# Eight row scatters of a pass: in one burst, or one by one behind score units

**Profiler page.** How to read it: one execution, slowest core, us unless ns; L and a number is a source line. 1 busy time by engine, 2 the same in 40 slices (tenths; PEclk the granted TensorE clock), 3 DMA queues, 4 the chain that set the end, 5 groups by cost and what they waited for, 6 DMA issues and landing times. The chain is left out here.

```text
span 2571.3 us, 50804 instructions
## 1 busy us (share of the span) xinstructions
PE 2074.3 (81%) x14166; PEld 1402.1 (55%) x14166; DVE 1594.8 (62%) x6106; ACT 1359.4 (53%) x2893; POOL 869.1 (34%) x937
## 2 busy tenths in 40 slices
PE   6898989898998989949999656767676676599995
PEld 3565656565665656626665444544545454365663
DVE  3677777777777777736555346565656655355552
ACT  4787878787887878715444332323323232154442
POOL 3111111111111111126777613222131313177776
PEclk8888888888888888869999967677777777799998
DMA  5100000000000000036877511101010100477874
GB/s 199 61 18 19 18 19 18 19 15 18 18 18 19 18 15 18 14 112 156 179 175 171 108 29 32 31 27 35 25 37 25 33 25 25 134 155 174 181 178 81
DMA packets 126099, 170.64 MB, mean 66 GB/s; under 512 B 17288, under 2 KB 93968, under 8 KB 125888
## 3 DMA queue, kind: packets, MB, share of 16 engines
q1 hardware_dynamic: 62400, 122.50, 15.1%
q0 software_dynamic: 51968, 37.26, 9.8%
q10 hardware_dynamic: 11520, 8.39, 1.2%
HBM read 111.96 MB, written 56.12 MB: 65 GB/s over the span
## 5 line engine op out<-in xcount | busy, mean ns | idle before, releaser
L1066 ACT ACTIVATE z<-z,nm 128x256 f32<-128x256 f32 x1024 | 440.8, 500 | 113.8 <-DVE nm L1315 113.0
L1315 DVE CUSTOM_DVE_ANT_0 z<-bank_S,big 128x256 f32<-128x256 f32 x1024 | 379.2, 420 | 184.7 <-PE bank_S L1588 130.7
L937 POOL DMA_INDIRECT sent<-rows,slots x256 | 249.2, 973 | 241.1 <-DVE slots L1398 166.1
L1475 DVE SCALAR_TENSOR_TENSOR both<-both,bank_E 128x512 f32<-128x512 f32 (+1 forms) x228 | 155.5, 682 | 229.5 <-ACT both L1136 229.4
L1007 POOL DMA_INDIRECT out_x<-yo,xs x152 | 236.1, 1553 | 119.9 <-ACT yo L1150 43.9
L1007 POOL DMA_INDIRECT x<-yo,xs x152 | 235.4, 1549 | 119.9 <-DMA x<-yo,xs 43.7
L1588 PE MATMUL bank_S<-kx,qx 32*128 32x256 f32 x1024 | 212.0, 367 | 73.6 <-issue 33.2
L922 POOL COPY seen<-seen 128x8 f32<-128x8 f32 x32 | 6.1, 189 | 742.7 <-DVE picked L1282 707.8
L1588 PEld LDWEIGHTS bank_S<-kx,qx 32*128 32x128 f32 x1024 | 129.2, 212 | 159.3 <-issue 91.8
L1669 PE MATMUL bank_E<-xbh,w_gu 128*128 128x512 f32 (+1 forms) x342 | 180.5, 528 | 38.8 <-DMA w_gu<-w_split 26.4
L1136 ACT ACTIVATE both<-bank_E 128x512 f32<-128x512 f32 (+1 forms) x228 | 137.8, 605 | 93.9 <-PE bank_E L1671 90.2
(11 more groups left out here) (214 smaller groups left out, 4408.3 us busy)
## 6 DMA issues: line engine op xcount, KB each, us to landing
w_gu<-w_split SPq DMA_DIRECT2D x76, 704.0 KB, 5.5
xs<-sent SPq DMA_DIRECT2D x76, 264.0 KB, 2.8
w_dn<-w_split SPq DMA_DIRECT2D x76, 192.0 KB, 5.3
w_split<-w_gu SPq DMA_DIRECT2D x7, 704.0 KB, 3.2
both<-in_w_raw SPq DMA_DIRECT2D x8, 544.0 KB, 4.9
xin<-in_x SPq DMA_DIRECT2D x16, 256.0 KB, 2.8
sent<-rows,slots POOLq DMA_INDIRECT x256, 2.3
x<-xo ACTq DMA_DIRECT2D x16, 256.0 KB, 2.3
```

The costliest lines, as they stand in the source:

```text
L937: pool.indirect_dma_start(out=sent, out_offset=bass.IndirectOffsetOnAxis(ap=slots[:, n:n + 1], axis=0), in_=rows[:, k, t, :], in_offset=No ...
L1066: last = act.activation(zt, zt, ACT.Exp, bias=nm[:, n % NM_RING, t:t + 1], scale=-1.0)
L1315: last = dve.tensor_tensor_reduce(z[:, n % Z_RING, t * SEQ:(t + 1) * SEQ], bank[s][:, t * SEQ:(t + 1) * SEQ], bias_a[:, h, P - P * t:P - P ...
L1475: dve.scalar_tensor_tensor(out=a, in0=a, scalar=1.0, in1=in_blocks(q)[0:m, :], op0=ALU.add, op1=ALU.mult).then_inc(ba_ready, 1)
```

**Old kernel.**

| what | value |
|---|---|
| time, median of 3 runs | 2576.91 us (2573.3 to 2583.58) |
| time of the profiled execution | 2573.14 us |
| its span | 2571.3 us |
| TensorE busy | 2074.3 us (81%) |
| VectorE busy | 1594.8 us (62%) |
| ScalarE busy | 1359.4 us (53%) |
| GpSimd busy | 869.1 us (34%) |
| indirect DMA instructions of "place" (L937) | 256, 249.2 us busy, 973 ns each |
| granted TensorE clock, mean | 0.849 of full speed |

**Reference program.**

```python
def _L0_attn_a_ref(hidden_states, Wq, bq, Wk, bk, Wv, bv, rel_bias):
    ...
    scores = jnp.einsum('bqhd,bkhd->bhqk', q, k) / math.sqrt(dh)
    ...
    attn = jax.nn.softmax(scores + bias[None], axis=-1)
    context = jnp.einsum('bhqk,bkhd->bqhd', attn, v).reshape(B, S, D)
    return context

def _L0_ffn_ref(x, sg, su, sd, rg, ru, rd, wr, rb):
    ...
    shared_out = _expert(x, sg, su, sd)
    probs = jax.nn.softmax(x @ wr.T + rb, axis=-1)
    scores, idx = jax.lax.top_k(probs, TOP_K)
    scores = scores / scores.sum(axis=-1, keepdims=True)
    w = jnp.sum(scores[..., None] * jax.nn.one_hot(idx, E_ROUTED, dtype=x.dtype), axis=-2)
    out = shared_out
    for e in range(E_ROUTED):
        out = out + w[..., e:e + 1] * _expert(x, rg[e], ru[e], rd[e])
    return out

x = x + attn_a(_layernorm(x))     # 16 heads of 8, 256 tokens of one sequence, relative bias
x = x + ffn(_layernorm(x))
x = x + attn_b(_layernorm(x))     # attends across the 32 sequences at each position
x = x + ffn(_layernorm(x))
```

**Patch.**

`place` becomes eight steps in the plan, each with an estimate of 1.27 us on GpSimd in place of one of 10.0 us. Step n is to follow the score eviction of unit 16 + 3n // 2 (16, 17, 19, 20, 22, 23, 25, 26) of the attention beside it, in the plan and, in A passes that have a pass beside them, by a semaphore wait of GpSimd. The plan lets the last part of "norm2" depend on the last of the eight. As `order` runs on the new estimates, it may give another order of steps on the other engines as well. B passes have no such wait, and the same eight steps in a row.

```diff
--- before.py
+++ after.py
@@ -168,7 +168,7 @@
 
     "turn2": {"pe": 0.5, "act": 0.5}, "begin": {"dve": 1.0, "pe": 0.1, "pool": 0.7},
     "logits": {"pe": 1.6, "dve": 0.3}, "route": {"dve": 0.6, "act": 0.1}, "twin": {"pool": 1.2},
-    "tally": {"pool": 1.6}, "rank": {"pe": 0.7, "dve": 0.8}, "place": {"pool": 10.0},
+    "tally": {"pool": 1.6}, "rank": {"pe": 0.7, "dve": 0.8}, "place": {"pool": 1.27},
     "gate": {"pe": 0.7, "act": 0.5, "dve": 0.6}, "up": {"pe": 0.7, "dve": 0.6},
     "down": {"pe": 0.9}, "sum": {"act": 0.5}, "end": {"pe": 0.5, "dve": 0.6, "act": 0.1},
 }
@@ -182,6 +182,9 @@
     "experts": {"first": "longest chain", "experts": 1.0, "hand over": 0.1},
 }
 OWN = 0.06
+
+def paced(n):
+    return 16 + 3 * n // 2
 
 def needs_attention(kind, eng, step, n):
 
@@ -238,7 +241,7 @@
     if step == "norm2":
         return [("dve", "norm2", n - 1) if n else ("dve", "context", 2 * GROUPS - 1) if kind == "A"
                 else ("dve", "bout", 0)] \
-            + ([("pe", "turn2", 0), ("pool", "place", 0)] if n == NORM_PARTS - 1 else [])
+            + ([("pe", "turn2", 0), ("pool", "place", 2 * TOK - 1)] if n == NORM_PARTS - 1 else [])
 
 def needs_experts(eng, step, n):
 
@@ -257,7 +260,7 @@
     if step == "rank":
         return [("pool", "tally", 0)] if eng == "pe" else [("pe", "rank", 0)]
     if step == "place":
-        return [("dve", "rank", 0), ("pool", "twin", 0)]
+        return [("dve", "rank", 0), ("pool", "twin", 0), ("dve", "scores", paced(n))]
     if step == "begin":
         return {"pe": [("dve", "begin", 0)], "dve": [("act", "turn2", 0)], "pool": []}[eng]
     if step == "gate":
@@ -335,7 +338,8 @@
 def steps_experts():
 
     out = [("turn2", 0), ("begin", 0), ("logits", 0)]
-    out += [("route", n) for n in range(ROUTE_PARTS)] + [("twin", 0), ("tally", 0), ("rank", 0), ("place", 0)]
+    out += [("route", n) for n in range(ROUTE_PARTS)] + [("twin", 0), ("tally", 0), ("rank", 0)]
+    out += [("place", n) for n in range(2 * TOK)]
     for i in range(FT):
         out += [("gate", i), ("up", i), ("down", i)]
     return out + [("sum", 0), ("end", 0)]
@@ -927,16 +931,18 @@
                                            ).then_inc(tallied, 1)
                 elif step == "place":
 
-                    pool.wait_ge(routed, p.count(same(1), 1))
-                    pool.wait_ge(slots_ready, p.count(same(1), 1))
-                    pool.wait_ge(twinned, p.count(same(2), 2))
-                    alone(pool)
-                    for t in range(TOK):
-                        for k in range(2):
-                            n = 2 * t + k
-                            pool.indirect_dma_start(
-                                out=sent, out_offset=bass.IndirectOffsetOnAxis(ap=slots[:, n:n + 1], axis=0),
-                                in_=rows[:, k, t, :], in_offset=None).then_inc(scattered, 16)
+                    if n == 0:
+                        pool.wait_ge(routed, p.count(same(1), 1))
+                        pool.wait_ge(slots_ready, p.count(same(1), 1))
+                        pool.wait_ge(twinned, p.count(same(2), 2))
+                        alone(pool)
+                    if p.kind == "A" and p.next(1):
+
+                        pool.wait_ge(emptied[f"S{paced(n) % 2}"], use(p.next(1), f"S{paced(n) % 2}", paced(n) // 2))
+                        alone(pool)
+                    pool.indirect_dma_start(
+                        out=sent, out_offset=bass.IndirectOffsetOnAxis(ap=slots[:, n:n + 1], axis=0),
+                        in_=rows[:, n % 2, n // 2, :], in_offset=None).then_inc(scattered, 16)
 
             first = Pass("A", 0)
             keep(first)
```

**Estimate beforehand.** The prediction took ordinary work, not the scatters, to bind the A passes. Scatter moves and reordering added 0 us, so 2576.9 + 0 = about 2576 us; it predicted 2575 us, range 2555 to 2596.

**After the run.** Slower: a run takes 4.0% more time than it did.

| | time, median | lowest to highest | ratio to before, 95% interval |
|---|---|---|---|
| before | 2572.29 us (10 runs) | 2564.06 to 2583.58 | |
| after | 2676.41 us (10 runs) | 2668.82 to 2681.46 | 1.040 (1.038 to 1.0419) |

The account below looks back on a forecast made before the run.

Parts of the forecast that it names:

- The burst harms nobody, so spacing it gains nothing: A passes: score instructions on VectorE run no slower in a way worth removing during the scatter burst; units there take 1.22 us.
- The pace hardly binds, a scatter moves by 0 to 0.5 us: Waits for score units in A passes: most units are done when the burst starts, so scatters move 0 to 0.5 us.
- Rank loses about 9 us of urgency and may come some instructions later: Planned order on TensorE and VectorE: place's estimate falls from 10.0 to 1.27 a step, so routing and rank lose urgency.
- This moves other work by tenths of a microsecond either way, 0 us in the sum: Effect of the later routing and rank on other work: tenths of a microsecond either way, adding 0 to the sum.
- The strongest way to slower: Later rank delays down products and next projections, 1.5 us in each of 14 passes: 2598 us; slower by over 0.5%: chance 0.23.
- The scatters have 16 us of slack before their source is rewritten: End of the scatter burst in an A pass: some 16 us remain before the normalisation that must not overwrite its source ends.
- 2576.9 + 0 = about 2576 us: The prediction's sum for the whole kernel: 2576.9 us plus 0 us from the change.

**Why the planner did it, and the clock.**

`order` calls a step urgent by the longest chain of work that hangs on it in the plan. Worked out from `WORK` and the dependencies, this chain is 13.0 us for rank in the kernel before, nearly all of it through the one place of 10.0 us, and 4.27 us in the changed kernel. The chain of the last unit's score product is 13.75 us in both. The last down product, with the sum, the end, the turn, the projections and the spreads behind it, has a chain of 14.57 us, and this never counted for rank: in the plan only the first down product depends on rank, and the third doesn't depend on the first. So rank had been early thanks to an estimate of the scatters, and not thanks to the work that it really holds up. A plan with the down products linked was not run.

**The change with its steps linked.** One dependency more, in the plan alone.

```diff
     if step == "place":
-        return [("dve", "rank", 0), ("pool", "twin", 0), ("dve", "scores", paced(n))]
+        return [("dve", "rank", 0), ("pool", "twin", 0), ("dve", "scores", paced(n))] \
+            + ([("pool", "place", n - 1)] if n else [])
```

> The changed kernel with one dependency added in the plan alone: step n of place follows step n - 1. The longest chain behind rank then runs through all eight steps again, and the planner puts rank on TensorE behind unit 15 (31 in the changed kernel, 17 in the kernel before). The paced waits and everything that is computed stay. Theory (the unlinked steps took rank's urgency away, and that alone made the order bad): the loss goes, 2560 to 2600 us, ratio 0.995 to 1.011. Rival (the pacing in the plan, which ties the scatters to units 16 to 26, spoils the order by itself): over 2630 us, ratio over 1.022.

Rank's chain is 15.26 us in this plan. It took 2621.46 us, ratio 1.0177 (1.0143 to 1.0211), between the two forecasts. The mean stretch without evictions falls from 24.1 to 14.1 us, so the link mends the boundary, and more than half of the loss comes back: 45 us are left, against the 2576.57 us that the kernel before took beside this run. VectorE's wait for the scatters isn't it:

```profile
  DVE nm L1322: 95.1, 59
...
  DVE rows L1253: 3.9, 1
```

The paced waits held GpSimd 95.1 us here, and nobody waited longer for it than before. The A stage still takes 47 us more than before (last eviction at 1138.4 us); 19 us of this are the stretches (15 x 1.3 us), and some 27 us lie inside the passes, in an order that is neither the old nor the changed one. Which of its moves costs them is open. The plan of the B passes changes too on ScalarE and VectorE, and costs nothing that shows (1477.9 us behind the A stage, 1479.8 us before).

**More products in the stretch.** TensorE's clock falls in every such stretch. Windows of after, all engines (time; busy of PE, PEld, DVE, ACT, POOL; granted clock; DMA):

```profile
464.00:476.00 12.00, 10.69 (x72) 6.10 (x62) 7.33 (x35) 6.32 (x13) 7.54 (x8) 1.00 0.20 63
476.00:480.00 4.00, 2.02 (x9) 1.05 (x9) 3.90 (x11) 1.68 (x3) 0.93 (x2) 1.00 0.05 17
480.00:484.00 4.00, 3.33 (x9) 1.62 (x8) 0.07 (x1) 2.17 (x4) 1.53 (x4) 0.56 0.23 66
...
488.00:500.00 12.00, 11.94 (x40) 7.87 (x40) 6.37 (x34) 7.75 (x18) 0.00 (x0) 0.50 0.01 2
```

After a window in which TensorE was busy 2.02 of 4 us the granted clock goes to half, 1.2 of 2.4 GHz, and in the last row it is there still, with 11.94 of 12 us busy. Up to 480 us, and so for all of the 11.8 us ahead of the first spread, it is 1.00, and so it is ahead of the first spread in all 14 such stretches: the 147 us that these parts cost are not the clock's. It falls behind the stretches of the kernel before as well:

```profile
508.00:512.00 4.00, 1.73 (x6) 1.20 (x7) 0.86 (x5) 0.76 (x2) 1.53 (x4) 0.50 0.26 76
```

Over the A stage the granted clock is 0.83 in after and 0.88 before:

```profile
40.00:1204.00 1164.00, 1031.88 (x6504) 667.05 (x6503) 782.67 (x3810) 822.39 (x1798) 177.88 (x290) 0.83 0.07 21
```

```profile
40.00:1092.00 1052.00, 945.60 (x6499) 630.88 (x6498) 781.43 (x3812) 824.78 (x1796) 184.86 (x298) 0.88 0.07 24
```

The run adds products that nobody reads to the changed kernel, 15 a looped pass (the expectation says 14; the page counts 210 more, in 14 passes). In lines not shown TensorE also waits before two groups of them until the last eviction has emptied their bank; by its place behind the last unit that is over by then.

```diff
+            def idle_product(p, n):
+                if p.kind == "A" and not p.fixed:
+                    for _ in range(n):
+                        pe.matmul(bank["S1"][:, :], select[:, 0, :], select[:, :, :].rearrange("p k c -> p (k c)"),
+                                  start=True, stop=True)
...
+                idle_product(p, {"turn1": 1, "qk": 2 - 2 * n, "v": 1, "spread": 2 if n == 1 else 1}.get(step, 0))
...
+                    idle_product(p, 2)
                     pe.wait_ge(summed, p.count(same(1), 1))
```

> The changed kernel with 14 products of 128x512 more in each looped A pass, on TensorE, whose results nobody reads: 2 before the end step, and 1 or 2 before each of turn, projection, v and spread of the next pass, where TensorE waits in the stretch without score units. They add about 14 x 0.34 = 4.8 us of TensorE work a pass, part of it in time that it would wait. Theory A (the low clock after the stretch is a good part of the loss): the granted clock of the A stage rises from 0.82 towards 0.89 and the time falls by 20 us or more, to under 2656 us. Theory B (the serial chain is the loss and the clock only follows it): the time stays or grows by up to 14 x 3 = 42 us, 2676 to 2718 us, whatever the clock does.

It took 2750.34 us, ratio 1.0659 (1.0616 to 1.0703), 74 us over the changed kernel and more than either theory gave. The A stage and one boundary of it:

```profile
40.00:1270.00 1230.00, 1145.70 (x6680) 715.58 (x6679) 779.32 (x3795) 822.11 (x1789) 178.76 (x290) 0.81 0.06 20
```

```profile
494.00:498.00 4.00, 3.17 (x16) 1.77 (x14) 3.86 (x9) 1.05 (x3) 1.18 (x2) 1.00 0.05 17
498.00:502.00 4.00, 4.00 (x8) 1.86 (x9) 0.90 (x4) 1.73 (x3) 1.53 (x4) 0.62 0.17 50
502.00:506.00 4.00, 4.00 (x8) 1.59 (x7) 0.00 (x0) 1.19 (x2) 0.00 (x0) 0.50 0.05 15
...
522.00:526.00 4.00, 4.00 (x17) 2.89 (x15) 2.11 (x10) 2.52 (x6) 0.00 (x0) 0.50 0.00 0
526.00:530.00 4.00, 4.00 (x38) 2.50 (x36) 2.48 (x16) 2.96 (x8) 0.00 (x0) 0.97 0.00 0
```

The clock did not rise (0.81 against 0.83). It fell among the spreads again, although TensorE was busy 3.17 us of the 4 before and had stood idle for no longer than 0.83 us at a time since 470 us, and was back only in the window from 526 us. So the run doesn't tell what the clock costs: its fall was not prevented. It does tell that what is added in the stretch is paid: TensorE's busy time rose by 118 us over the changed kernel (2278.3 against 2160.2 us) and the time by 74 us, and the mean stretch from 24.1 to 29.0 us, 15 times, which is all of it; the passes between stay at 49.4 us. The expectation priced a product at 0.34 us; in the trace one takes 0.50 us in the median, 0.39 at the least and 0.80 at the most.

**Why the prediction was wrong.**

The main cause of the 104 us is the order of steps that the planner prints for the A passes, not anything that the scatters do: it puts rank, and with it the shared expert's last products, behind the attention's last unit, and the next pass can't start until they are through. With the changed kernel's order and the old burst the kernel took 2678.46 us; with the old order and the new, paced scatters 2572.84 us; the kernel before took 2572.60 us beside them.

- **The burst harms nobody, so spacing it gains nothing.** Right: paced scatters in the old order gave a ratio of 1.000 (0.998 to 1.0021).
- **The pace hardly binds, a scatter moves by 0 to 0.5 us.** About right in the old order, where the waits held GpSimd 9.4 us in 16 waits. In the changed kernel it missed: rank gives the slots so late that the first scatter goes at 466.3 us, behind a last eviction that ends at 464.5 us. There the eight are the same burst as before, merely later.
- **Rank loses about 9 us of urgency and may come some instructions later.** The loss of urgency was right: by the planner's estimates the longest chain behind rank fell from 13.0 to 4.27 us. Its effect was not. The planner takes the step that can start first and uses the longest chain to choose among steps that tie; steps that could start as soon as their engine was free all tie, and the attention's last score product has a chain of 13.75 us. Rank went from behind score unit 17 to behind unit 31, the last, and routing began behind unit 19 instead of 7.
- **This moves other work by tenths of a microsecond either way, 0 us in the sum.** This is the step that failed. Rank shares its bank with the down products, the end of the expert work and the transposes that open the next pass. With rank last, all of these and the projections run in single file when no score unit is left to run beside them, and only then the eight spreads that lay out q and k. The first spread starts 11.8 us after the last eviction in place of 1.3 us, in 14 of 15 stretches between passes: 147 us. In all, the stretch without an eviction grew from 12.9 to 24.1 us in the mean, 15 times; the passes got back 59 of these 169 us, and in the profiled executions the A stage was 110 us longer.
- **The strongest way to slower: rank, the down products and the projections come later, 1.5 us in each of 14 passes, 2598 us.** The mechanism is the one that happened, and its size is what was wrong: 104 / 14 = 7.4 us a pass, five times as much. It had been sized as a shift by a unit or so, not as work that leaves the overlap altogether.
- **The scatters have 16 us of slack before their source is rewritten.** This fits what was measured in the old order: with all eight held until the last unit was done, some 17 us later than before, VectorE's rewrite waited for them 16 times, 19.1 us in all, and the kernel lost 31 us. In the changed kernel VectorE waited twice, 9.9 us.
- **2576.9 + 0 = about 2576 us.** The sum is 2577; nothing hangs on it.

What the prediction left out is where rank's urgency came from. In the plan the chain behind rank ran through the one scatter step of 10.0 us and not through the down products and the next pass's start, since only the first of the three down products depends on rank there. Eight steps of 1.27 us that all hang on rank and not on one another leave a chain of one of them. When step n was made to follow step n - 1 in the plan, more than half of the loss came back (2621.46 us against 2576.57 us beside it) and the mean stretch fell to 14.1 us. Of the other 45 us some 19 us are the stretches, which are still longer than before; the rest is unexplained.

Part of the price may be TensorE's clock, whose granted mean in the A stage is 0.83 after and 0.88 before, with 86 us more of busy time for the same products. It isn't the 147 us: in all 14 stretches the granted clock is 1.00 until the spreads begin. An estimate of the most that it can have added is the full speed that was not granted, (1 - 0.83) x 1164 us after less (1 - 0.88) x 1052 us before, 198 - 126 = 72 us, part of it inside the passes, which nevertheless became shorter. How much of this was really lost was not separated: 15 extra products a pass in the stretch left the clock at 0.81 and cost 74 us.

The Trainium skill, "PSUM — Partial Sum Buffer", section "Engine vs sequencer instructions", says that the queues of ScalarE and VectorE are strictly first in, first out, and that matmuls start and complete in program order. The trace of the changed kernel agrees: rank at 462.79 us ran just after the last score product that the plan had put ahead of it, and the down products planned behind it started at 465.3 us, though their last input had been written by 444.6 us. That is why an order printed at build time is worth as much as a wait.

**What to carry to other kernels.**

When a static planner orders the queues, a cost estimate or a dependency is an edit of every engine's program. Before asking what the edited step costs, print the new order and look at what moved, above all at work that used to run beside the main loop and now stands behind it. If one step is split into several that its engine runs one after another, link them in the plan, or the chain that made their producer urgent is gone. And where a step's place hangs on one estimate, see whether the work that it really holds up is linked to it in the plan: here it was not, and a large estimate of something else had stood in for it.

**What the hardware showed unexpectedly.**

A busy TensorE doesn't at once have its full clock: in the changed kernel the granted clock was at 0.50 from 488 to 500 us with 11.94 of 12 us busy. With the extra products it was at 0.50 in the windows from 502 to 506 and from 522 to 526 us, with 4.00 of 4 us busy in both, and back at 0.97 in the next. The Trainium skill, "TensorE: Matmul & The Clock Gate", section "HAM oscillation — how this bites in real kernels", describes a clock that falls to half when TensorE waits between bursts. The trace agrees that it falls after a thin window (2.02 of 4 us busy, then 0.56), but extra products in the gaps did not prevent it here: it fell as well, to 0.62, behind a window with 3.17 of 4 us busy, and in the 28 us before it TensorE had stood idle for no longer than 0.83 us at a time.
